# Copying, subtracting and signalling each split chunk in two halves

**Profiler page.** How to read it: one execution, slowest core, us unless ns; L and a number is a source line. 1 busy time by engine, 2 the same in 40 slices (tenths; PEclk the granted TensorE clock), 3 DMA queues, 4 the chain that set the end, 5 groups by cost and what they waited for, 6 DMA issues and landing times.

```text
span 2446.5 us, 29098 instructions
## 1 busy us (share of the span) xinstructions
PE 2410.7 (99%) x9488; PEld 1725.1 (71%) x9488; DVE 2178.2 (89%) x1755; ACT 1073.0 (44%) x862; POOL 0.7 (0%) x7
## 2 busy tenths in 40 slices
PE   8999999999999999999999999999999999999998
PEld 4555555556777777777777777778888887777776
DVE  8999999999989899898889988898888888887887
ACT  2222222234233323323332333576666666666665
POOL 0000000000000000000000000000000000000000
PEclk9999999999999999999999999999999999999999
DMA  9888889897666667667666766899999999999997
GB/s 398 326 319 318 319 315 331 321 337 290 258 257 250 257 261 263 247 246 264 256 259 241 257 258 260 307 372 385 384 383 383 382 369 359 356 369 365 353 371 281
DMA packets 126748, 766.20 MB, mean 313 GB/s; under 512 B 14080, under 2 KB 17920, under 8 KB 126720
## 3 DMA queue, kind: packets, MB, share of 16 engines
q1 hardware_dynamic: 110880, 738.25, 79.2%
q10 hardware_dynamic: 15840, 27.60, 3.1%
HBM read 746.95 MB, written 18.84 MB: 313 GB/s over the span
## 4 chain that ended last, share of the span: by engine, by line
PE 82%; DVE 6%; DMA 6%; ACT 3%; issue 2%; DVEq 0%; SPq 0%; ACTq 0%
PE second_half_ps L632 13%; PE first_half_ps L632 13%; PE first_half_ps L647 8%; PE first_half_ps L640 7%; PE first_half_ps L642 7%; PE second_half_ps L640 7%; PE second_half_ps L642 7%; PE second_half_ps L647 7%; DMA raw<-adj 6%; DVE a_lo L450 4%; PE part_ps L647 3%; PE part_ps L640 3%; PE part_ps L642 3%; ACT a_hi L333 3%; DVE acc L465 1%
## 5 line engine op out<-in xcount | busy, mean ns | idle before, releaser
L450 DVE TENSOR_TENSOR a_lo<-raw,a_hi 125x2000 fp32r<-125x2000 f32 x496 | 1109.7, 2240 | 240.2 <-ACT a_hi L333 233.2
L333 ACT ACTIVATE a_hi<-raw 125x2000 fp32r<-125x2000 f32 x496 | 930.2, 1878 | 842.0 <-DMA raw<-adj 342.1
L465 DVE TENSOR_TENSOR acc<-acc,raw 125x2000 f32<-125x2000 f32 x360 | 805.5, 2238 | 6.9
L640 PE MATMUL first_half_ps<-a_hi,feat_lo 125*128 125x500 f32 x992 | 414.1, 417 | 8.7 <-ACT a_hi L333 8.7
L640 PE MATMUL second_half_ps<-a_hi,feat_lo 125*128 125x500 f32 x992 | 408.6, 412 | 4.2 <-ACT a_hi L333 3.8
L642 PE MATMUL first_half_ps<-a_hi,feat_hi 125*128 125x500 f32 x992 | 386.1, 389 | 0.0
L642 PE MATMUL second_half_ps<-a_hi,feat_hi 125*128 125x500 f32 x992 | 385.3, 388 | 0.0
L632 PE MATMUL first_half_ps<-raw,feat_f 125*128 125x500 f32 x832 | 363.4, 583 | 0.0
L632 PE MATMUL second_half_ps<-raw,feat_f 125*128 125x500 f32 x832 | 360.4, 582 | 0.0
L647 PE MATMUL second_half_ps<-a_lo,feat_hi 125*128 125x500 f32 x992 | 269.6, 393 | 9.5 <-DVE a_lo L450 9.1
L647 PE MATMUL first_half_ps<-a_lo,feat_hi 125*128 125x500 f32 x992 | 270.9, 395 | 7.8 <-DVE a_lo L450 5.8
(11 more groups left out here) (63 smaller groups left out, 910.6 us busy)
## 6 DMA issues: line engine op xcount, KB each, us to landing
raw<-adj SPq DMA_DIRECT2D x704, 1000.0 KB, 6.4
x_and_d<-x1d ACTq DMA_DIRECT2D x20, 258.0 KB, 6.3
x_in<-x_and_d ACTq DMA_DIRECT2D x20, 258.0 KB, 7.7
x_in<-xs ACTq DMA_DIRECT2D x20, 256.0 KB, 2.6
scaled_h<-res ACTq DMA_DIRECT2D x20, 256.0 KB, 2.2
stage<-scaled_h SPq DMA_DIRECT2D x20, 256.0 KB, 5.1
out<-res SPq DMA_DIRECT2D x20, 256.0 KB, 2.2
feat_f<-items SPq DMA_DIRECT2D x14, 256.0 KB, 9.7
```

The costliest lines, as they stand in the source:

```text
L333: nc.scalar.activation(a_hi[0:P, ph.split_slot(pos)], raw[0:P, pos % ph.raw], ACT.Copy).then_inc(a_hi_ready, 1)
L450: nc.vector.tensor_tensor(a_lo[0:P, s], raw[0:P, pos % ph.raw], a_hi[0:P, s].bitcast(f32), ALU.subtract).then_inc(a_lo_ready, 1)
L465: nc.vector.tensor_tensor(acc[0:P], acc[0:P], raw[0:P, pos % ph.raw], ALU.add).then_inc(summed, 1)
L640: nc.tensor.matmul(bank, feat_lo[0:P, slot, t], a_hi[0:P, s, t], start=opens and t == 0, stop=False)
```

**Old kernel.**

- time, median of 3 runs: 2452.58 us (2452.46 to 2452.84)
- span of the profiled execution: 2446.5 us
- TensorE (PE) busy: 2410.7 us, 99%
- VectorE (DVE) busy: 2178.2 us, 89%
- ScalarE (ACT) busy: 1073.0 us, 44%
- copy to `a_hi`, 496 times: 1878 ns each
- subtraction to `a_lo`, 496 times: 2240 ns each
- row-sum addition, 360 times: 2238 ns each
- transfers into `raw`, 704 times: 1000 KB each, 6.4 us from issue to landing

**Reference program.**

```python
h = jnp.maximum(_layernorm(x), 0.0)
h_items = item_feat @ W_item.T + b_item
x = x + relu(adj @ h_items + (h @ W_user.T + b_user))
h = jnp.maximum(_layernorm(x), 0.0)
d = adj.sum(axis=1) ** -0.5                  # 0 where the sum is 0
x = x + ((d[:, None] * adj * d[None, :]) @ h) @ W.T + b
```

**Patch.** The copy and the subtraction of a split chunk each become two instructions of two tiles, each with its own signal. TensorE waits for each half before the matmuls that read it, `a_hi` and `a_lo` alike. The counts of both semaphores double. The order of the matmuls within a bank is the same; where two banks are fed (phase B) they now alternate by halves.

```diff
-                        read, count = a_lo_ready, value(oph.splits(ob, opos))
+                        read, count = a_lo_ready, value(2 * oph.splits(ob, opos))
...
                     act.wait_ge(a_hi_used, old)
-                    act.wait_ge(a_lo_ready, old)
-                nc.scalar.activation(a_hi[0:P, ph.split_slot(pos)], raw[0:P, pos % ph.raw], ACT.Copy).then_inc(
-                    a_hi_ready, 1)
+                    act.wait_ge(a_lo_ready, 2 * old)
+                for t in range(0, C, 2):
+                    nc.scalar.activation(a_hi[0:P, ph.split_slot(pos), t:t + 2], raw[0:P, pos % ph.raw, t:t + 2],
+                                         ACT.Copy).then_inc(a_hi_ready, 1)
...
-                dve.wait_ge(a_hi_ready, ph.splits(b, pos))
...
-                nc.vector.tensor_tensor(a_lo[0:P, s], raw[0:P, pos % ph.raw], a_hi[0:P, s].bitcast(f32),
-                                        ALU.subtract).then_inc(a_lo_ready, 1)
+                for t in range(0, C, 2):
+                    dve.wait_ge(a_hi_ready, 2 * ph.splits(b, pos) - 1 + t // 2)
+                    nc.vector.tensor_tensor(a_lo[0:P, s, t:t + 2], raw[0:P, pos % ph.raw, t:t + 2],
+                                            a_hi[0:P, s, t:t + 2].bitcast(f32), ALU.subtract).then_inc(a_lo_ready, 1)
...
-                pe.wait_ge(a_hi_ready, ph.splits(b, pos))
-                for bank, slot, opens, closes in made:
-                    for t in range(C):
-                        nc.tensor.matmul(bank, feat_lo[0:P, slot, t], a_hi[0:P, s, t], start=opens and t == 0,
-                                         stop=False)
-                        last = nc.tensor.matmul(bank, feat_hi[0:P, slot, t], a_hi[0:P, s, t], start=False, stop=False)
+                for half in range(2):
+                    pe.wait_ge(a_hi_ready, 2 * ph.splits(b, pos) - 1 + half)
+                    for bank, slot, opens, closes in made:
+                        for t in range(2 * half, 2 * half + 2):
+                            nc.tensor.matmul(bank, feat_lo[0:P, slot, t], a_hi[0:P, s, t], start=opens and t == 0,
+                                             stop=False)
+                            last = nc.tensor.matmul(bank, feat_hi[0:P, slot, t], a_hi[0:P, s, t], start=False,
+                                                    stop=False)
                 last.then_inc(a_hi_used, 1)
-                pe.wait_ge(a_lo_ready, ph.splits(b, pos))
-                for bank, slot, opens, closes in made:
-                    for t in range(C):
-                        last = nc.tensor.matmul(bank, feat_hi[0:P, slot, t], a_lo[0:P, s, t], start=False,
-                                                stop=closes and t == C - 1)
+                for half in range(2):
+                    pe.wait_ge(a_lo_ready, 2 * ph.splits(b, pos) - 1 + half)
+                    for bank, slot, opens, closes in made:
+                        for t in range(2 * half, 2 * half + 2):
+                            last = nc.tensor.matmul(bank, feat_hi[0:P, slot, t], a_lo[0:P, s, t], start=False,
+                                                    stop=closes and t == C - 1)
                 last.then_inc(chunk_used, 1)
```

**Effect.** The edit saved 0.68% of the run time.

The changed kernel takes 2434.63 us (median of 4 runs, 2431.75 to 2436.57) beside 2452.52 us (4 runs, 2448.64 to 2452.84) for the kernel before: ratio 0.9932, 95% interval 0.9921 to 0.9944, or 17 us by the ratio. A second set of runs gave 0.9936 (0.9916 to 0.9956). The profiled execution of before was the quickest of its four, 2448.64 us, and that of after took 2434.57 us, so the two traces differ by 14 us and not by 18.

A forecast was written before the change was run, and what follows sets the result against it. It took TensorE to bound most of the run, with room in phase D's buffer loop; -8 (D) - 1 (C) - 1 (first chunk) + 3 (A) = -7 us gave 2445.5 us, predicted as 2445, range 2430 to 2460.

The forecast's parts named there:

- Phase D has room: Phase D: late chunks starve TensorE; 15 of 300 us are lost, about 21 us over some 430.
- Halves shorten the way of a buffer by 0.65 us: Phase D buffer loop: overlapping copy and subtraction take 3.6 us, not 4.2, off a loop of some 12 us.
- Longer queueing eats over half of it: Phase D: with DMA share already 0.95, queueing swallows over half the saving, VectorE's extra work some more; gain 8 us.
- Phase A pays 3 us: Phase A: VectorE, busy 435 of 450 us, gets some 10 us more work; late buffers cost 3 us.
- Phase B neither gains nor loses: Phase B: TensorE is busy 600.0 of 600 us; VectorE, busy 544 of 600, can take the extra work.
- Phase C gains 1 us and the first chunk 1: Phase C, with 1.5 us idle in 300, gains 1 us; the kernel's first chunk gains another 1.
- the sum of -7 us: Whole kernel: -8 (phase D) - 1 (phase C) - 1 (first chunk) + 3 (phase A), giving 2445.5 us.
- the mechanism named for the main term: Phase D: waits run transfer, copy, subtraction, next transfer into the freed buffer; overlapping halves shorten this, gaining 8 us.
- The rival: VectorE limits phase A, added waits delay TensorE in A and B, D stays transfer-paced: 2462 us; slower by over 0.2%: 0.20.
- The picture of a loop that gives or takes time in proportion to its length: Phase D: 0.65 us off a buffer loop of some 12 us is worth 5% of the phase at most.

**Why the prediction was right in direction and too small.**

The main cause of the gain: in phase D (12 chunks per block, four buffers) the kernel is paced by its 1 MB transfers, whose engines were busy 0.95 of the time. Copy and subtraction in overlapping halves free a buffer 3.41 us after the copy starts, not 4.25 us (medians), and the transfer engines run dry less: idle 1.3 us per block of some 36 us in place of 2.1, share 0.97, 374 GB/s in place of 362, and the phase goes from 428.0 to 418.3 us. With the change in phase D alone the kernel took 0.9955 of the time before, 11 us less; with halved copy and subtraction but TensorE waiting for both halves 0.9959. With one of the two left whole nothing was gained (1.0019 with the subtraction whole, 1.0005 with the copy whole).

Point by point:

- Phase D has room (about 21 us), which late chunks cost: right. The phase gave back 9.7 us in the trace, and 15.5 us when the store of each finished block was moved behind one load as well. The forecast did not see that this store held up a load in every block.
- Halves shorten the way of a buffer by 0.65 us: right. It was 0.87 us for a chunk that met free engines (4.25 to 3.38), and 0.70 us in the mean of phase D's 144 chunks (4.50 to 3.80). VectorE's half took 1.195 us, as forecast from the 1000-element row of 1.20 us, and the copy's half 1.03 us against an estimate of 1.0.
- Longer queueing eats over half of it, so phase D gains 8 us: right, and the best step of the forecast. The 144 chunks go 36 times round the four buffers, so 0.70 us each time would be 25 us, and 9.7 us came. The median from issue to landing rose from 6.7 to 7.3 us in phase D. Part of the hit is luck: of the 0.74 us per block that the engines were idle less, 0.55 us lie at the store. The Trainium skill (Perfetto Trace Analysis, Optimizing Scalar/DVE Operations) says that "breaking up instructions may allow work to be completed sooner" where the two engines cause bubbles without being saturated; in phase D (VectorE busy 0.81 of the stretch before) the trace agrees, but only with both halved.
- Phase A pays 3 us, because the halves add some 10 us to VectorE, which has nearly no slack left there: wrong, and the term that was most mis-sized. The forecast charged about 0.2 us per chunk (two records of 1.20 us and a gap); a pair of halves takes 2.31 us, 0.07 us more than the whole, because there is no gap and the second starts before the first's record ends. Over 450 us of phase A, before and after:

```profile
L450 DVE TENSOR_TENSOR a_lo<-raw,a_hi 125x2000 fp32r<-125x2000 f32 x41 | 91.8, 2239 | 8.3 <-ACT a_hi L333 7.6
L451 DVE TENSOR_TENSOR a_lo<-raw,a_hi 125x1000 fp32r<-125x1000 f32 x82 | 94.5, 1194 | 5.9 <-ACT a_hi L334 4.0 <-PE first_half_ps L633 1.0 <-issue 0.2
```

  The same 41 chunks kept VectorE busy 2.7 us longer (3.2 us for all 48, not 10), and its idle time ahead of them fell by 2.4 us, so the cost was nearly made good by shorter waits. Three profiles with everything in halves have phase A at 542.2, 542.4 and 543.9 us, four with nothing halved there at 545.3, 545.6, 546.3 and 548.0: 3.5 us shorter in the mean, not 3 us longer. With only the copy or only the subtraction in halves it was 544.5 us. Why the phase became shorter, and did not merely stay as it was, was not tried and stays open.
- Phase B neither gains nor loses: wrong by 2.5 us. Its blocks last 84.40 us before and 84.21 after, with next to no spread. The shorter block appears in just those profiled kernels in which TensorE takes `a_lo` by halves, and not where only the producers are halved. There the `a_lo` matmuls of the two banks alternate every two, not every four. Why the matmuls' pace changes by it stays open. The forecast's reason, that no earlier signal can shorten a phase in which TensorE is busy 600.0 of 600 us, did not hold.
- Phase C gains 1 us and the first chunk 1: half seen. Phase C was 452.3 us before and 454.2, 451.2 and 451.3 us in three profiles with all in halves; the longer one lost its time in its first block (67.2 us, 65.0 before). The first block of phase A ended 0.4 us sooner (79.5 us, 79.9 before), which phase A's figure contains.

So the sum of -7 us should have been about -10 (D) -3.5 (A) -2.5 (B) = -16 us, which is the ratio's 17 us but for one. (These lengths come from the profiles, the ratio from all runs.) The predicted 2445 us against 2434.63 us is a size error of two terms, A and B, and of 2 us in D; the mechanism named for the main term was the one at work. The rival, that VectorE becomes the limit of phase A and phase D stays at its transfers' rate, did not come about: VectorE's added work was a third of what was feared, and phase D's rate rose.

The picture of a loop that gives or takes time in proportion to its length would have misled as a price: with buffers freed only after the last matmul in phase D, 1.1 to 1.6 us later, the kernel lost 0.19% (0.05 to 0.33%), 4.6 us of phase D, nearly all in its last block. But that figure is no price of a late release either. The engines' idle time rose by 1.2 us per block in one stretch and fell by 1.05 us in another, where SyncE had been waiting for a finished block's result ahead of a load. What has to be counted is the idle time of the transfer engines, stretch by stretch. Moving that store behind the load that it held up, and nothing else, gave 0.9955; that and the change together gave 0.9888. So the change gains as much with that stall gone as with it in place, and does not live on an earlier store.

**What to carry to other kernels.**

Where transfers into a few buffers are busy 95% of a phase, count when their engines run dry and what frees a buffer or issues the load just ahead of that; a shorter release path gains mainly what it takes off that idle time. Halve both steps of such a chain: halving the copy or the subtraction alone gained nothing. Price an instruction that is cut in two by the time from the first start to the last end where such pairs can be seen, not by the sum of the records (0.07 us here, not 0.15). A nearly saturated engine can take a little more work if the same change removes waits of its own, so set its slack against its wait rows and not against its busy share alone, and look for a waiting store in the queue that issues the loads.

**What the hardware showed that was not expected.**

- In phase D the time from issue to landing changes with when the loads are issued, and the rate hardly does: with buffers freed after the last matmul, before, and with the change, medians of 5.3, 6.7 and 7.3 us went with 360, 362 and 371 GB/s in the same 350 us. The Trainium skill (DMA: Bandwidth & Descriptors, Measured (HBM→SBUF, 128 partitions, SWDGE, issued from GpSimd)) has 341 GB/s for 1 MB transfers and 425 GB/s for 16 MB; the 360 to 371 GB/s of this kernel's 1 MB loads, issued by SyncE with more than one under way, lie in between. In phase C, slices of before reach 425 to 437 GB/s:

```profile
GB/s 418 425 429 427 427 410 424 418 407 410 388 363 316 89 343 437 420 433 420 425 415 426 418 425 407 399 358 203 115 407 427 427 427 427 422 418 416 414 425 416
```

  (40 slices of 1700 to 1850 us.) The two dips to 89 and 115 GB/s show no cost: TensorE was busy 298.5 of 300 us in the stretch read of that phase.
- In 350 us of phase D SyncE's queue waited 42.1 us for the result that it was to store, ten times; with buffers freed after the last matmul it was 12.1 us, as the load ahead of the store went out 3.0 us later and the load behind it only 0.4 us later. The wait for the result and the wait for a buffer overlap, and only the longer one counts. Before (total us, times, longest):

```profile
SPq L284 <- DVE res L572: 42.1, 10, 5.1
```

  and with buffers freed after the last matmul:

```profile
SPq L267 <- PE first_half_ps L647: 151.6, 59, 3.0
SPq L267 <- PE second_half_ps L647: 111.7, 57, 3.6
SPq L284 <- DVE res L572: 12.1, 10, 1.3
```
